# First sampling layer: left corners weighed with weights from PSUM, right corners with weights from SBUF

### What does this kernel compute?

```python
x = x + _L0_conv_ref(_gn(x), ...)      # attention over all pixels
x = x + _L1_conv_ref(_gn(x), ...)      # deformable 3x3 convolution
x = x + _L2_conv_ref(_gn(x), ...)      # diagonal LSTM, two directions
x = x + _L3_conv_ref(_gn(x), ...)      # adaptive deformable 3x3 convolution

# inside _L1_conv_ref: K2 = 9 taps, 4 corners of each tap, one learnt mask per tap
sampled = (hh * hw)[:, None] * gather(y0, x0) + (hh * lw)[:, None] * gather(y0, x0 + 1) \
        + (lh * hw)[:, None] * gather(y0 + 1, x0) + (lh * lw)[:, None] * gather(y0 + 1, x0 + 1)
sampled = sampled * mask[:, None]
return jnp.einsum('nckhw,ock->nohw', sampled, wk)
```

### What does the change do?

In the first sampling layer the weights of corners 0 and 1 (left) stay in `W4`, which now lies in PSUM bank 6 as in the second layer, and those of corners 2 and 3 (right) go to a new SBUF tile `W2`. The one multiplication of a tile becomes two, each over half of the elements. The second sampling layer's code gives the same instructions as before.

```diff
-        W4 = (sb("corner_w", [P, 4 * CT])[:, :] if att else PS[:, 6, 0:4 * CT]).rearrange("p (r q) -> p r q", q=4)
+        W4 = PS[:, 6, 0:4 * CT].rearrange("p (r q) -> p r q", q=4)
+        W2 = sb("right_w", [P, CT, 2]) if att else None
@@ corner_weights
-                    ins = v.tensor_tensor(W4[:, :, n], yw[:, 0].rearrange(flat), xw[:, :, :].rearrange(flat), ALU.mult)
+                    w = W2[:, :, n - 2] if att and n >= 2 else W4[:, :, n]
+                    ins = v.tensor_tensor(w, yw[:, 0].rearrange(flat), xw[:, :, :].rearrange(flat), ALU.mult)
@@ weigh_corners
-                v.tensor_tensor(g4, g4, w4, ALU.mult).then_inc(weighed, 1)
+                if not att:
+                    v.tensor_tensor(g4, g4, w4, ALU.mult).then_inc(weighed, 1)
+                    return
+                halves = GB[:, g].rearrange("p k (q c) -> p k q c", q=4)
+                for lo, w in ((0, W4[:, t * TAPS:(t + 1) * TAPS, 0:2]), (2, W2[:, t * TAPS:(t + 1) * TAPS, :])):
+                    h = halves[:, :, lo:lo + 2, :]
+                    ins = v.tensor_tensor(h, h, w.unsqueeze(3).to_broadcast([P, TAPS, 2, C]), ALU.mult)
+                ins.then_inc(weighed, 1)
```

### Where does the old version spend its time?

One profiled execution on the slowest core, in us unless ns is written; L12 is line 12 of the kernel. 1 busy time (PEld: TensorE's weight loads), 2 busy tenths in 40 slices (PEclk: granted clock), 3 DMA queues, 4 the chain that ended last, 5 costly groups with the idle time before them and its releaser, 6 DMA issues. The chain is left out here.

```text
span 13585.9 us, 114139 instructions
## 1 busy us (share of the span) xinstructions
PE 7541.4 (56%) x29878; PEld 2754.6 (20%) x29878; DVE 6158.6 (45%) x8183; ACT 4787.4 (35%) x7391; POOL 7988.2 (59%) x7857
## 2 busy tenths in 40 slices
PE   7776777767677776752289982233232323232332
PEld 2222222222222222211023321111111111111111
DVE  2434334343433434334456654444444454444444
ACT  6654555555455554531156651111111111111100
POOL 0375766757576775767600005677666677676776
PEclk9888888888788887875599995566565655565665
DMA  0222222222222222227533336243434343432332
GB/s 8 64 88 86 87 86 86 89 84 90 85 86 84 89 90 84 89 90 170 146 86 82 81 87 130 90 119 98 111 97 115 95 119 98 111 97 92 98 95 89
DMA packets 1169071, 1280.20 MB, mean 94 GB/s; under 512 B 795967, under 2 KB 924415, under 8 KB 1164671
## 3 DMA queue, kind: packets, MB, share of 16 engines
q0 software_dynamic: 338688, 925.30, 22.8%
q1 hardware_dynamic: 815710, 347.84, 10.9%
q10 hardware_dynamic: 14368, 3.21, 0.1%
HBM read 1080.00 MB, written 195.82 MB: 94 GB/s over the span
## 5 line engine op out<-in xcount | busy, mean ns | idle before, releaser
L420 POOL DMA_INDIRECT b_gathered<-table,b_iu x3528 | 4211.8, 1194 | 1325.7 <-issue 984.0
L420 POOL DMA_INDIRECT d_gathered<-table,d_iu x3528 | 3664.6, 1039 | 1622.3 <-issue 1039.7
L538 PE MATMUL PS<-ident,d_sample 128*128 128x128 f32 (+1 forms) x1960 | 513.2, 426 | 2852.2 <-DVE d_sample L895 1643.8
L883 DVE TENSOR_TENSOR b_gathered<-b_gathered,b_corner_w 128x2304 f32<-128x2304 f32 x392 | 1002.9, 2558 | 2163.9 <-DMA b_gathered<-table,b_iu 2144.8
L516 PE MATMUL PS<-b_key 64*128 64x448 f32 (+1 forms) x5600 | 1589.5, 649 | 144.8 <-ACT b_weights L690 113.6
L690 ACT ACTIVATE b_weights<-PS 128x896 f32<-128x896 f32 (+1 forms) x1400 | 1271.5, 908 | 967.9 <-PE PS L516 467.6
L526 PE MATMUL PS<-b_weights,b_values 128*64 128x448 f32 (+1 forms) x5600 | 1473.3, 611 | 18.4 <-issue 11.7
L883 DVE TENSOR_TENSOR d_gathered<-d_gathered,PS 128x2304 f32<-128x2304 f32 x392 | 1000.3, 2552 | 782.3 <-DMA d_gathered<-table,d_iu 704.5
L693 ACT ACTIVATE b_weights<-b_weights 128x896 f32<-128x896 f32 (+1 forms) x1400 | 1330.1, 950 | 44.3
L699 ACT ACTIVATE d_sampleT<-PS 128x512 f32<-128x512 f32 x392 | 233.4, 595 | 2783.4 <-PE PS L538 1512.3
L538 PE MATMUL PS<-ident,b_sample 128*128 128x128 f32 (+1 forms) x1960 | 417.8, 362 | 1382.7 <-DVE b_sample L895 1345.8
(11 more groups left out here) (224 smaller groups left out, 9505.4 us busy)
## 6 DMA issues: line engine op xcount, KB each, us to landing
b_gathered<-table,b_iu POOLq DMA_INDIRECT x3528
d_gathered<-table,d_iu POOLq DMA_INDIRECT x3528
l_x_and_h<-xs SPq DMA_DIRECT2D x224, 224.0 KB, 3.9
hs<-l_hT SPq DMA_DIRECT2D x224, 224.0 KB, 2.8
d_h<-hs SPq DMA_DIRECT2D x32, 1554.0 KB
table<-b_table_rows SPq DMA_DIRECT2D x208, 128.0 KB, 1.9
table<-d_table_rows SPq DMA_DIRECT2D x208, 128.0 KB
xs<-b_key SPq DMA_DIRECT2D x14, 1568.0 KB
```

The costliest lines, as they stand in the source:

```text
L420: pool.indirect_dma_start(GB[:, g, k, :], None, tables[b], bass.IndirectOffsetOnAxis(ap=ix, axis=0)).then_inc(gathered[g], 16)
L538: mm = pe.transpose(PS[0:n, 5 + 2 * (s // 4), (s % 4) * P:(s % 4 + 1) * P], S[:, t % 2, s * P:s * P + n], K.ident[:, :])
L883: v.tensor_tensor(g4, g4, w4, ALU.mult).then_inc(weighed, 1)
```

### How long did it take before?

| what | value |
|---|---|
| time, median of 3 runs | 13554.72 us (13549.01 to 13587.85) |
| the profiled execution | 13587.85 us, span 13585.9 us |
| first sampling layer, first to last `b_drain` (L414) | 510.1 to 6685.4 us |
| second sampling layer, first to last `d_drain` (L414) | 8232.6 to 13551.3 us |
| 2500 to 3300 us, busy in these 800 us | PE 592.18, DVE 348.45, ACT 425.39, POOL 542.59 |
| GpSimd's waits for the table (L414, SyncE's queue), both layers | 1046.7 us in 7 waits |

### Did it help?

The edit cost 1.1% of the run time.

| kernel | median us | runs | ratio to before, 95% interval |
|---|---|---|---|
| before | 13579.85 (13527.88 to 13690.54) | 12 | |
| changed | 13732.49 (13690.26 to 13761.81) | 12 | 1.011 (1.0087 to 1.0132) |

The kernel became slower, by 1.1%, where 13120 us had been forecast. The profiled execution of the changed kernel took 13746.17 us, with a span of 13744.4 us; its granted clock over the span was 0.737, against 0.739 before.

The account below looks back on a forecast made before the run. GpSimd's gathers, held by VectorE, were taken to pace the first sampling layer. A likely gain of 447 us (260 at the small size), of which attention might take back some tens, led to 13120 us, range 13020 to 13270.

Parts of the forecast that it names:

- GpSimd sets the pace in the first layer: First sampling layer: GpSimd issues gathers back to back, 0.30 us apart, while TensorE waits 1345.8 us for samples.
- A multiplication with both operands in SBUF holds a gather, one with weights in PSUM doesn't: VectorE's weighing, first layer: halving its SBUF-only part shortens the hold on gathers by 1.2 us a tile.
- The gain is 0.95 x 392 x 1.2 = 447 us: First sampling layer: 392 tiles, nearly all with gathers beside them, each save 1.2 us, for 447 us at the likely size.
- small gain of 260 us: First sampling layer: the low case, with 0.7 us saved a tile instead of 1.2, for 260 us.
- Attention on TensorE has slack in a chunk and less afterwards, which may take back some tens of us: Attention beside first-layer sampling: TensorE has spare time, less after the change, which may cost some tens of us.
- The stated way to the other side: First-layer weighing: PSUM half still holds GpSimd, second instruction adds 0.15 us a tile, 59 us in all; slower: 0.03.

### Why was the prediction wrong?

The forecast was 13120 us, with 0.93 for a faster kernel. The changed kernel took 13732.49 us against 13579.85 us, a ratio of 1.011 (1.0087 to 1.0132). The main cause is this: VectorE's holds on GpSimd had been slowing down the gathers, and gathers that come faster keep back the news of what TensorE has done. ScalarE's waits for matmuls that by their records had long ended rose from 372 to 1811 us, so that attention became the pace of the layer and the layer ended 157.6 us later. With all of the change kept and a pause of 1.45 us put into each tile on GpSimd, the ratio to the kernel before was 0.9991 (0.9972 to 1.0009), and such waits came to 28 us.

Step by step (a pair of images has seven chunks, a chunk seven tiles of nine gathers):

- **GpSimd sets the pace in the first layer.** Right for the kernel before, as far as waits go: TensorE waited 1345.8 us for samples, and GpSimd 28.8 us for buffers.
- **A multiplication with both operands in SBUF holds a gather, one with weights in PSUM doesn't.** Right. The estimate was a hold shorter by 1.2 us a tile; the mean gather fell from 1194 to 1034 ns, 1.44 us a tile. The Trainium skill, "SBUF — State Buffer", section "Who interferes with whom", says that a VectorE instruction with two SBUF inputs contends with a GpSimd instruction that reads SBUF. This case's traces agree: a gather begun during such a multiplication took 2.99 us instead of 0.94.
- **The gain is 0.95 x 392 x 1.2 = 447 us.** Wrong, for it took the time freed on GpSimd (566 us in all) for time gained by the layer. That came true only where there was no attention beside it: the last pair of images took 633.0 us on GpSimd instead of 698.1. The pairs before it lost 222.7 us. Nor did the stated range, which ended at 13270 us, hold the forecast's own small gain of 260 us, which gives 13295 us.
- **Attention on TensorE has slack in a chunk and less afterwards, which may take back some tens of us.** This is the step that failed. The slack was read from TensorE's waits for samples, as if all that TensorE has done reached ScalarE at once however dense the gathers are. Before, TensorE was busy for 75.2 us of a 96.3 us chunk, and the 63 gathers with the 0.30 us between them came to 94.1 us of it. In the changed kernel TensorE was busy for 74.8 us and the gathers came to 84.0 us, yet the chunk took 104.9 us, with ScalarE waiting for late results. With one gather a tile instead of nine, a chunk with the same work of TensorE and ScalarE took 66.8 us, without one late result. So the slack was there against slower gathers and gone against faster ones, and 222.7 us were lost where some tens had been allowed for.
- **The stated way to the other side**, the multiplication from PSUM still holding GpSimd, for 13614 us, did not happen; the kernel is slower for another reason. With all four weights in PSUM, which frees GpSimd further (1009 ns a gather) and needs one multiplication, the kernel took 1.0451 of the time before. With the weighing left out almost wholly, with no PSUM read at all (1001 ns a gather), it took 1.0559. So reading PSUM isn't the cause, and nor is the second instruction, which the kernel with the pause has too. Two halves took 1.35 us each instead of 2.56 us for the whole, 0.14 us more a tile, as had been estimated.

How it works in the trace: ScalarE waits for matmuls whose records had ended up to 27.6 us earlier. In two of these waits, 13.8 and 15.7 us after the end of the matmuls, the trace has the update of TensorE's semaphore only 0.02 us before ScalarE started. Waits of this kind, more than 1 us after that end, came to 372 us before, 1811 us after, and 28 us with the pause. VectorE then stands in its own program at the addition that ends an attention chunk (2194.0 us instead of 703.7), weighs nothing, and GpSimd waits for free buffers (727.1 us instead of 28.8).

It isn't a matter of bytes: with the gathered rows cut to a quarter the ratio was 1.0148 (1.0129 to 1.0167). It needs no long break either: nine memsets of 0.30 us in a tile, which put gathers 1.42 us apart instead of 1.25, gave 0.9974 (0.9956 to 0.9992). Whether the issuing of the gathers or their number does it is open. What also stays open is the path on which gathers and TensorE meet, and whether TensorE itself runs late or only its signals do. The Trainium skill, "SBUF — State Buffer", section "Who interferes with whom", says that TensorE and ScalarE never wait on anyone. That speaks of ports of SBUF, and no run here shows that such a port is the path; but as a rule for planning it doesn't carry over to this kernel, where the chain of TensorE and ScalarE took 66.8 us a chunk without most of the gathers and 104.9 us with them. Here the measurement decides.

Signs of it were in the kernel before. In its first sampling layer 372 us of ScalarE's waits had matmuls that had long ended by their records, while the attention of the first pair, with neither gathers nor samples beside it, took 46.9 us a chunk without one late matmul. The second sampling layer showed it far more: there all weights already come from PSUM and no attention runs, and 1033 us of ScalarE's waits in front of its sample evictions were for transposes that had ended more than 1 us before, up to 19.0 us. The lines below are one of them. The five transposes ended at 8677.66 us by their record, 10.48 us before the eviction that waited for them.

```profile
8676.33 1.33 PE L538 MATMUL PS<-ident,d_sample 128*128 128x128 f32 x5 [9.09 <-issue]
```

```profile
8688.14 0.60 ACT L699 ACTIVATE d_sampleT<-PS 128x512 f32<-128x512 f32 x1 [11.86 <-remote]
```

The forecast took this layer as the model of a gather that isn't held, and never asked what such gathers do to TensorE's results.

### What carries over to other kernels?

Before a stream of gathers on GpSimd is made faster, look at what the engines beside it do in the same stretch: pair their waits with the instructions that they wait for, and where the releaser had ended long before by its record, expect that chain to grow longer as the stream gets denser. A stall that looks like a loss can be what keeps another chain quick, and a deliberate gap is a quick test of that: 0.17 us more from gather to gather was enough here. Slack read from waits tells what an engine has to spare at the present pace of the one beside it; whether it lasts at a faster pace has to be looked at.

### What did the runs show of the hardware?

- With gathers 1.25 us from start to start on GpSimd, results of TensorE reached ScalarE up to 27.6 us after their modelled end. With gathers 1.42 us apart in the first sampling layer no result there was over 1 us late, and the kernel was as fast as with the holds (0.9974).
- It needs no attention beside it: in the second sampling layer of the kernel before, where none runs, 1033 us of ScalarE's waits were for transposes that had ended more than 1 us before.
- In the stretch of the changed kernel that was looked at, it grew to 4.3 us while TensorE's granted clock was full (1.00 in 3208.1 to 3231.9 us), so the lower clock afterwards (0.57 in the next 24 us, with TensorE busy for 8.91 us) didn't start it.
- Where no pause was put in, the less the gathers were held, the slower the kernel: 1034, 1009 and 1001 ns for a mean gather went with ratios of 1.011, 1.0451 and 1.0559. With nine short memsets a tile it was 1005 ns and 0.9974.
- Cutting a gathered row from 256 to 64 elements left an unheld gather at 0.94 us on GpSimd, as long as before.
